# Causal chunked attention and a top-2 expert layer: stacked rows interleaved by head, maxima written into the query tile, weight and token loads reordered

**Trace summary.** The page is one execution under the profiler, slowest core; times in us unless marked ns, Lnnn a source line. Parts: engine busy times, 40 slices in busy tenths (PEclk is TensorE's granted clock), DMA queues, the critical chain, the costliest instruction groups (busy, mean ns, idle before and its releaser), DMA issues.

```text
span 185.4 us, 3118 instructions; the slowest of 8 cores (180.2 to 185.4 us)
## 1 busy us (share of the span) xinstructions
PE 163.0 (88%) x991; PEld 103.7 (56%) x991; DVE 112.2 (61%) x425; ACT 104.3 (56%) x203; POOL 54.0 (29%) x104
## 2 busy tenths in 40 slices
PE   6989888985498999989979889899999999999960
PEld 5677766462246565575654545655666565566520
DVE  7389788775138877767599616065644808744231
ACT  8898597461528657574364676913384546354111
POOL 7776075221346275231134423300020000300002
PEclk9999999999659999999999999999999999999995
DMA  4525836998200202000000000254200034540001
GB/s 88 167 62 160 262 97 207 281 293 271 83 0 19 72 0 85 4 0 0 0 4 0 2 0 4 57 174 146 84 0 0 0 103 129 151 135 0 0 0 57
DMA packets 8688, 14.81 MB, mean 80 GB/s; under 512 B 1680, under 2 KB 2960, under 8 KB 8416
## 3 DMA queue, kind: packets, MB, share of 16 engines
q1 hardware_dynamic: 8672, 14.61, 26.5%
HBM read 10.51 MB, written 3.70 MB: 77 GB/s over the span
## 4 chain that ended last, share of the span: by engine, by line
PE 49%; issue 16%; DMA 9%; ACT 8%; SPq 7%; DVE 5%; POOL 3%; POOLq 1%; ACTq 0%; DVEq 0%
PE ps L770 10%; PE ps L755 9%; PE ps L875 8%; DMA sbc<-w_in 7%; PE ps L858 6%; PE ps L725 5%; SPq L491 3%; DMA stacks<-y1l 2%; ACT probs L1005 2%; SPq L514 2%; PE ps L901 2%; ACT q_full L995 2%; POOL y1l L622 1%; DVE ps L1140 1%; PE ps L793 1%
## 5 line engine op out<-in xcount | busy, mean ns | idle before, releaser
L1140 DVE CUSTOM_DVE_ANT_0 ps<-ps,neg 128x512 f32<-128x512 f32 (+3 forms) x128 | 60.2, 514 | 23.9 <-PE ps L725 23.2
L1005 ACT ACTIVATE probs<-ps 128x512 f32<-128x512 f32 (+1 forms) x96 | 47.6, 530 | 24.7 <-PE ps L755 24.5
L755 PE MATMUL ps<-q_full,k_head 128*128 128x512 f32 (+3 forms) x128 | 40.5, 365 | 7.6 <-ACT probs L1005 4.4
L603 POOL TENSOR_SCALAR_AFFINE_SELECT probs<-probs 128x128 f32<-128x128 f32 x64 | 24.7, 408 | 58.6 <-ACT probs L1005 58.6
L725 PE MATMUL ps<-k_head,q_base 128*128 128x512 f32 (+3 forms) x128 | 37.5, 336 | 0.8 <-DVE q_base L1129 0.8
L755 PEld LDWEIGHTS ps<-q_full,k_head 128*128 128x128 f32 x128 | 23.2, 193 | 24.1 <-ACT probs L1005 15.3
L1045 ACT ACTIVATE hs<-ps,packed 128x512 f32<-128x512 f32 x32 | 21.9, 690 | 24.4 <-PE ps L858 24.1
L1250 DVE TENSOR_TENSOR hs<-hs,sbc 128x512 f32<-128x512 f32 x32 | 21.3, 688 | 22.3 <-ACT hs L1045 15.0
L875 PE MATMUL ps<-hs,w 128*128 128x512 f32 x64 | 31.9, 595 | 0.0
L770 PE MATMUL ps<-probs,v_aug 128*32 128x256 f32 (+2 forms) x384 | 27.3, 367 | 0.7 <-POOL probs L603 0.7
L725 PEld LDWEIGHTS ps<-k_head,q_base 128*128 128x128 f32 x128 | 22.5, 194 | 2.2 <-DVE q_base L1129 1.2
(11 more groups left out here) (124 smaller groups left out, 166.0 us busy)
## 6 DMA issues: line engine op xcount, KB each, us to landing
sbc<-shares SPq DMA_DIRECT2D x16, 256.0 KB, 3.3
stacks<-y1h SPq DMA_DIRECT2D x8, 256.0 KB, 3.3
k_head<-stacks SPq DMA_DIRECT2D x24, 48.0 KB
q_base<-stacks SPq DMA_DIRECT2D x24, 48.0 KB
stacks<-y1l SPq DMA_DIRECT2D x4, 256.0 KB, 3.9
w<-w_in SPq DMA_DIRECT2D x1, 1024.0 KB, 9.3
sbc<-w_in SPq DMA_DIRECT2D x1, 1024.0 KB, 13.1
wqk<-wqk_in SPq DMA_DIRECT2D x4, 128.0 KB, 3.5
```

The lines of the kernel that those rows point to most:

```text
L603: G.affine_select(out=v, in_=v, compare_op=ALU.is_ge, fill=0.0, base=0, pattern=pattern, channel_multiplier=-1).then_inc(causal, 1)
L755: mm = nc.tensor.matmul(score_bank(n)[:, at:at + T - P * i], k_head[:, GH * g + j, P * i:P * i + P], q_full[:, (NG * b + g) % 2, P * i:T], ...
L1005: A(probs[:, gg % 2, j, at:at + width], score_bank(n)[:, 0:width], ACT.Exp).then_inc(exp_done, 1)
L1140: ins = V.tensor_tensor_reduce(scores, scores, neg[:, T - P * (i + 1):T], 1.0, MASKED, ALU.add, ALU.max, smax[:, GH * g + j, i:i + 1])
```

**Old kernel.**

| | before |
|---|---|
| time, median of 3 runs | 186.8 us (185.68 to 190.38) |
| profiled execution, its own time | 187.13 us |
| its span, slowest core (core 2) | 185.4 us |
| spans of the eight cores | 180.2 to 185.4 us |
| core 2: span, mean granted clock | 185.4 us, 0.970 |
| core 6: span, mean granted clock | 180.2 us, 0.996 |
| core 2, granted clock from 50 to 58 us | 0.70 |
| core 6, granted clock from 50 to 58 us | 1.00 |
| busy on core 2: PE, DVE, ACT, POOL | 88%, 61%, 56%, 29% |
| core 2, 16 to 60 us: longest PE wait | 4.4 us, for ACT's exponentials (L1005) |

**Task.**

```python
q = (x @ Wq.T + bq).reshape(B, T, H, D)          # k, v alike
scores = einsum('bqhd,bkhd->bhqk', q, k) * attn_scale[0]
scores = where(mask, -inf, scores)               # _chunk_mask, chunks of 64
out = einsum('bhqk,bkhd->bqhd', softmax(scores), v).reshape(B, T, C)
x = layernorm(x + out @ Wo.T + bo)
probs = softmax(x @ Wg); top_vals, top_idx = top_k(probs, 2)   # renormalised
h = relu(einsum('ebsd,edh->ebsh', xm, W1) + b1)
y = einsum('ebsh,ehd->ebsd', h, W2) + b2         # summed with the top-2 shares
x = layernorm(x + y)
```

**Patch.** Row r of head j goes from partition 32j + r to partition 4r + j: the four heads of a group are interleaved, 96 data rows first, then 8 maximum rows (two for each head) in partitions 96 to 103. Each of the eight groups has a query tile of its own. The maxima are turned into eight rows by four small matmuls, and ScalarE writes these eight rows into the query tile itself; the copy of the query tile by TensorE and the second tile are gone. A stacked query tile read back from memory is one transfer in place of four. Key weights are reordered by VectorE and query weights by ScalarE as it scales them. GpSimd no longer zeroes the maxima's tile and a query tile, and zeroes rows 96 to 127 of six query tiles instead. The load of the first weights stands alone in slot 6; token rows come in slots 18 and 36, the second weights in slot 44; the split of the first weights starts at slot 28.

```diff
 SPLIT = 3
+LANES = GH * D
+DATA = SPLIT * LANES
+MAXIMA = DATA + 2 * GH
 EPS = 1e-5
...
     put(57, "place_v", 1, 1)
-    put(6, "load_w2")
     put(6, "load_w1")
+    put(18, "load_x", 0)
+    put(36, "load_x", 1)
+    put(44, "load_w2")
     for i in range(W_PIECES):
-        put(24 + 8 * i, "split_high", i)
-        put(26 + 8 * i, "split_low", i)
-    put(30, "residual_in", 0)
-    put(45, "residual_in", 1)
+        put(28 + 8 * i, "split_high", i)
+        put(30 + 8 * i, "split_low", i)
+    put(35, "residual_in", 0)
+    put(56, "residual_in", 1)
     def mix(b, slots):
...
         group_of = sb("group_of", [P, NG])
+        row_of = sb("row_of", [P, GH])
         one_rows = sb("one_rows", [P, GH])
+        scaled_q = sb("scaled_q", [P, NG, P])
+        stacked_k = sb("stacked_k", [P, STACKED_GROUPS, P])
         wvo = sb("wvo", [P, 2, P])
...
         high = sb("high", [P, 3, T], F32R)
-        q_base = sb("q_base", [P, 3, T], F32R)
+        queries = sb("queries", [P, B * NG, T], F32R)
         k_head = sb("k_head", [P, HEADS, T], F32R)
-        q_full = sb("q_full", [P, 2, T], F32R)
         smax = sb("smax", [P, HEADS, NT])
-        nmax = sb("nmax", [P, 2, NT, P], F32R)
+        nmax = sb("nmax", [P, 2, NT, 2 * GH], F32R)
         probs = sb("probs", [P, 2, GH, HALF_EXP])
...
             return stack_done, n + 1 - sum(stacked_on_pool(m) for m in range(n))
-        def rows_of(j):
-            return slice(ROWS * j, ROWS * j + ROWS)
+        def rows_of(j, end=DATA):
+            return slice(j, end, GH)
         def run(stages, slot):
...
         shares = nc.dram_tensor("shares", (B, E, T), F32, kind="Internal").ap()
-        stacks = nc.dram_tensor("stacks", (B, 2, NG * GH, SPLIT, D, T), F32, kind="Internal").ap()
+        stacks = nc.dram_tensor("stacks", (B, 2, NG, SPLIT, LANES, T), F32, kind="Internal").ap()
         block = ctx.enter_context(nc.Block())
...
             sp.dma_start(wqk[:, 0], wqk_in[0]).then_inc(wqk_loaded[0], 16)
-            sp.dma_start(packed[:, 0:BV], packed_in[:, 0:BV]).then_inc(columns_loaded, 16)
+            permuted = packed_in.rearrange("(j r) c -> r j c", r=ROWS)
+            sp.dma_start(packed[:, 0:BV], permuted[:, :, 0:BV]).then_inc(columns_loaded, 16)
             sp.dma_start(xT[:, 0, :], xT_in[0]).then_inc(xT_loaded[0], 16)
...
             for g in range(NG):
-                sp.dma_start(bias_in[GH * D * g:GH * D * (g + 1), :],
-                             packed_in.rearrange("(j r) c -> j r c", r=ROWS)[:, 0:D, BQ:BQ + 2 * NG]).then_inc(own_bias_loaded, 16)
+                sp.dma_start(bias_in[LANES * g:LANES * (g + 1), :],
+                             permuted[0:D, :, BQ:BQ + 2 * NG]).then_inc(own_bias_loaded, 16)
             sp.dma_start(packed[:, BV:PACKED], packed_in[:, BV:PACKED]).then_inc(packed_loaded, 16)
...
             def load_w1():
-                sp.dma_start(x_tok[:, 0], x_in[0]).then_inc(x_loaded[0], 16)
                 sp.dma_start(w1, w1_in).then_inc(w1_loaded, 16)
-                sp.dma_start(x_tok[:, 1], x_in[1]).then_inc(x_loaded[1], 16)
+            def load_x(b):
+                sp.dma_start(x_tok[:, b], x_in[b]).then_inc(x_loaded[b], 16)
             def place_keys(n):
...
                 for j in range(GH):
-                    r, h = rows_of(j), GH * g + j
+                    r, h = rows_of(j, MAXIMA), GH * g + j
                     if n or j not in PLACED_ON_SCALAR:
...
                 for j in range(GH):
-                    sp.dma_start(k_head[ROWS * j:ROWS * j + SPLIT * D, GH * g + j, :].bitcast(F32),
-                                 stacks[b, 1, GH * g + j].rearrange("s d t -> (s d) t")).then_inc(keys_in[GH * g + j], 16)
+                    sp.dma_start(k_head[rows_of(j), GH * g + j, :].bitcast(F32),
+                                 stacks[b, 1, g].rearrange("s (d j) t -> j (s d) t", j=GH)[j]).then_inc(keys_in[GH * g + j], 16)
                 sp.wait_ge(stack_out[2 * b], 16 * SPLIT)
-                if n < 3:
-                    sp.wait_ge(stack_zeroed, 1)
-                else:
-                    sp.wait_ge(sm_done, UNITS * GH * (n - 2))
-                    sp.wait_ge(mr_done, n - 2)
-                for j in range(GH):
-                    sp.dma_start(q_base[ROWS * j:ROWS * j + SPLIT * D, n % 3, :].bitcast(F32),
-                                 stacks[b, 0, GH * g + j].rearrange("s d t -> (s d) t")).then_inc(queries_in[g], 16)
+                sp.dma_start(queries[0:DATA, n, :].bitcast(F32),
+                             stacks[b, 0, g].rearrange("s r t -> (s r) t")).then_inc(queries_in[g], 16)
             def spread(b):
...
                 read_stack(n)
-            stages = {"load_w2": load_w2, "load_w1": load_w1, "write_stack": write_stack, "read_stack": read_stack,
+            stages = {"load_w2": load_w2, "load_w1": load_w1, "load_x": load_x, "write_stack": write_stack, "read_stack": read_stack,
                       "spread": spread, "store": store}
...
                             base=0, pattern=[[-1, P]], channel_multiplier=1).then_inc(mask_set, 1)
-            G.memset(nmax[:, :, :, :].bitcast(F32), 0.0).then_inc(nmax_set, 1)
             link(G.memset(v_aug[:, :, :, :], 0.0))
...
             G.tensor_tensor(own_bias[:, 0:1], own_bias[:, 0:1], packed[:, SCALE:SCALE + 1], ALU.mult).then_inc(own_bias_set, 1)
-            for w in range(2):
-                G.tensor_copy(own[:, w, :].rearrange("p (g j d) -> p g j d", g=NG, d=D),
-                              wqk.rearrange("p g w (j r) -> p g w j r", r=ROWS)[:, :, w, :, 0:D]).then_inc(own_copied, 1)
-            G.memset(q_base[:, 2, :].bitcast(F32), 0.0).then_inc(stack_zeroed, 1)
+            G.tensor_copy(own[:, 0, :].rearrange("p (g r) -> p g r", g=NG), scaled_q[:, :, 0:LANES]).then_inc(own_copied, 1)
+            G.tensor_copy(own[:, 1, :].rearrange("p (g d j) -> p g d j", g=NG, j=GH),
+                          wqk[:, :, 1, :].rearrange("p g (j r) -> p g r j", r=ROWS)[:, :, 0:D, :]).then_inc(own_copied, 1)
+            pool.wait_ge(own_copied, 2)
+            G.memset(queries[DATA:P, STACKED_GROUPS:NG, :].bitcast(F32), 0.0).then_inc(queries_zeroed, 1)
+            pool.wait_ge(queries_zeroed, 1)
             G.memset(lgT[:, :], 0.0).then_inc(lgT_set, 1)
+            pool.wait_ge(lgT_set, 1)
+            G.memset(queries[DATA:P, NG:B * NG, :].bitcast(F32), 0.0).then_inc(queries_zeroed, 1)
+            pool.wait_ge(queries_zeroed, 2)
             def causal_head(n):
...
                 low = high[:, KEYS[gg % len(KEYS)] if w else QUERIES, :]
-                G.tensor_tensor(low if w else q_base[:, gg % 3, :], base[n % 2], low.bitcast(F32),
+                G.tensor_tensor(low if w else queries[:, gg, :], base[n % 2], low.bitcast(F32),
                                 ALU.subtract).then_inc(stack_pool_done, 1)
...
                 pe.wait_ge(xT_loaded[b], 16)
-                pe.wait_ge(wqk_loaded[g], 16)
-                if w == 0:
+                if w:
+                    pe.wait_ge(keys_stacked, g + 1)
+                else:
                     pe.wait_ge(wq_scaled_done, g + 1)
...
                 at = slice(half * T // 2, (half + 1) * T // 2)
-                mm = nc.tensor.matmul(qk_bank(n)[1][:, at], wqk[:, g, w, :], xT[:, b, at], start=True, stop=True)
+                mm = nc.tensor.matmul(qk_bank(n)[1][:, at], (scaled_q, stacked_k)[w][:, g, :], xT[:, b, at], start=True, stop=True)
                 if half == 1:
...
                     else:
-                        pe.wait_ge(queries_in[g], 16 * GH * (b + (g >= STACKED_GROUPS)))
+                        pe.wait_ge(queries_in[g], 16 * (b + (g >= STACKED_GROUPS)))
+                        pe.wait_ge(queries_zeroed, 1 + b)
                 if u == 0:
...
                     mm = nc.tensor.matmul(max_bank(n)[1][:, at:at + P * (i + 1)],
-                                          q_base[:, (NG * b + g) % 3, P * i:P * i + P],
+                                          queries[:, NG * b + g, P * i:P * i + P],
                                           k_head[:, h, 0:P * (i + 1)], start=True, stop=True, skip_group_check=True)
...
                 take("M", (rows_put, NG * b + g + 1))
-                nc.tensor.matmul(M, ident_r[:, :], q_base[:, (NG * b + g) % 3, :], start=True, stop=False)
                 for i in range(NT):
-                    mm = nc.tensor.matmul(M[:, P * i:P * i + P], nmax[:, g % 2, i, :], ident_r[:, :],
-                                          start=False, stop=(i == NT - 1))
+                    mm = nc.tensor.matmul(M[0:2 * GH, P * i:P * i + P], nmax[:, g % 2, i, :], ident_r[:, :],
+                                          start=True, stop=True)
                 mm.then_inc(mr_done, 1)
...
                     mm = nc.tensor.matmul(score_bank(n)[:, at:at + T - P * i], k_head[:, GH * g + j, P * i:P * i + P],
-                                          q_full[:, (NG * b + g) % 2, P * i:T], start=True, stop=True, skip_group_check=True)
```

(42 more changed lines are left out.)

**Forecast.** TensorE was taken to set the pace in the attention stage, broken by one stall for the first weights. Sum: 186.8 - 6.2 (stall, clock) - 2.5 (query copy) + 0.7 (start), about 179, taken as 179.5 us, range 176 to 183.3.

**Effect.** Slower: a run takes 5.4% more time than it did.

The changed kernel takes 197.93 us (median of 10 runs, 195.86 to 199.71); the kernel before, over 10 runs of its own on the same chips, 188.28 us. The ratio is 1.054, with a 95% interval of 1.048 to 1.060: slower by 5.4%. The profiled execution of the changed kernel took 199.6 us, one of its longer ones, with spans from 192.8 to 197.9 us. Readings of after are taken from core 0 (192.8 us) and set beside core 0 of before (181.3 us).

The account below looks back on a forecast made before the run.

Parts of the forecast that it names:

- fewer transfers free the queue a little: At the start, in the DMA queue: fewer transfers were to free it a little; no size was given.
- TensorE had waited for none of these data before: Start: group 1 keys and stacks of groups 2 and 3 come later; TensorE waited for none after 16 us, so 0 to 1 us.
- The first weights alone in their slot: Attention stage: load lands near 40 us, split starts near 47; stall and clock drop go, 5.2 us plus about 1 us gained.
- The copy of the query tile by TensorE: Between maxima and next scores: dropping eight copies of 493 ns, 3.9 us in all, was counted as 2 to 3 us gained.
- the four small matmuls keep their lengths: Matmuls of L739 that turn the maxima into rows: claimed unchanged in length, as these go by columns.
- GpSimd's later start: Before GpSimd's first stacking: changed memsets against 1.29 us of idle time, counted as a loss of 0 to 1 us.
- up to 1.6 us later: Start: claimed delay of the keys of group 1 and the stacks of groups 2 and 3, from GpSimd's memsets.
- The way to a slower kernel that was named: Groups 1 and 2: every-fourth-partition transfers and later stacking starve TensorE, stall plus clock drop, some 8 us; slower given 0.04.

**Why the prediction was wrong.**

**The measured outcome and its cause.** The forecast was 179.5 us (176 to 183.3) from 186.8, with 0.04 on slower; the kernel took 197.93 us, 5.4% more than the 188.28 us of before. The cause is the order in which the stacked rows lie in memory. Each 256 KB write of them named 16 blocks of 8 rows and now names 4 blocks of 32. The DMA share fell to 0.24 in the window of 16 to 24 us, where it was 0.77, and the last write of sequence 0 took 13.38 us in place of 3.88. With the blocks alone set back to 16 in the changed kernel that write took 3.28 us and the kernel 181.19 us; with 4 blocks alone in the kernel before it took 13.48 us and the kernel 211.08 us, against 187.64 us. That shows the cause from both sides, and the packet records show what the blocks do: with 4 blocks 4.2 packets are under way on average from 20 to 28 us and never more than 6, with 16 blocks some 16 while the writes run. The Trainium skill ("DMA: Bandwidth & Descriptors", section "Why a DMA increments its semaphore by 16 and not by 1") says that the slowest dimension of both sides sets how many of the 16 DMA engines a transfer uses, as the largest number up to 16 that divides it; 4 of 16 is 0.25, and the traces agree, with 0.24 in the changed kernel and 0.27 in the kernel before with 4 blocks, both from 16 to 24 us.

**The step that failed: "fewer transfers free the queue a little".** The prediction counted the reads (one in place of four) and the time GpSimd loses ahead of the writes. It took the writes themselves as unchanged, since their line is no part of the diff; only the declaration of the tensor they write to had changed its dimensions. No term of the sum stood for them. The clause is wrong for the reads too: four key reads of 0.70 us and one query read of 0.51 us hold SyncE's queue for 3.3 us in each group, where eight reads of 0.37 us held it for 2.9 us. And that TensorE had waited for none of these data before, the reason given for 0 to 1 us, told nothing of how late they could come: the read of the queries of group 2 was issued at 37.1 us in place of 23.1 us, 14 us later and not up to 1.6.

**How a slow write became 10 us.** ScalarE overwrites the rows that are being written out, for sequence 1, and waited 11.7 us for that; TensorE's program has sequence 1's projections in the first slots, so it stood for 6.2 us at one of them and for 3.8 us at the next matmul that waited for ScalarE, and the granted clock was 0.67 from 24 to 44 us. With rows of its own for sequence 1 the kernel was still at 199.43 us: TensorE then waited 10.5 us for the queries of group 2, which are read back from the same writes. So the late data alone are enough for the loss, without the shared rows. Later, sequence 1's writes of the changed kernel hold up the first weights, which land at 63.3 us, not near 40, and TensorE waits 2.6 us more.

**The first weights alone in their slot, 6.2 us expected.** The stall was read rightly, the size was too large. The new slots alone in the kernel before gave 183.59 against 187.64 us: 4.05 us. TensorE's wait of 2.4 and 4.4 us went on the two cores read, and from 41 to 58 us the granted clock was 1.00 on all eight. The term took all cores to come to the time of the one whose clock had not dropped, and that failed: in the profiled execution the clock dropped to 0.94 to 0.96 between 70 and 140 us on five cores, where it had been 1.00, and the spans still ran from 178.3 to 181.8 us. Why it drops there was not tested. The load did not become quick (8.3 and 10.2 us on two cores, where it had taken 13.1 and 11.2 us); it is issued with less ahead of it and asked for four slots later; it landed near 42.5 us on core 0, not near 40. In the changed kernel the gain could not show, as the slow writes pushed the load back by more than the slots gave.

**The copy of the query tile by TensorE, 2 to 3 us expected for leaving it out.** Putting the eight copies back into the kernel with 16 blocks cost 1.2 us (182.41 against 181.19, a difference that the intervals do not part), for 3.8 us of busy time at 481 ns each. Here the busy time of overlapping matmuls was not their price. It was also wrong that the four small matmuls keep their lengths: with 8 columns of weights in place of 128 they average 223 ns in place of 261 on core 0, once the stall is away.

**GpSimd's later start, 0 to 1 us expected.** About right: its first stacking came at 13.7 in place of 12.2 us, and moving 2.3 us of zeroing behind it took the kernel with 16 blocks from a ratio of 0.964 to 0.962, which cannot be told apart. The "up to 1.6 us later" is not what its rows add up to (0.95 + 1.81 - 0.53 us of memsets, less 1.29 us of idle time, is 0.94 us); the 1.5 us measured is near it all the same, so that figure is right by luck.

**The way to a slower kernel that was named**, transfers onto every fourth partition and the later stacking, for 187 to 190 us, had the right picture (TensorE starved at the early groups, then a lower clock), with the wrong cause. Neither makes the kernel slow: the one at 181.19 us has all of both. Without the write's layout the rest of the change ends inside the forecast range, at 181.19 us, in part by luck, as both gains in the sum were too large. Its gain of 6.4 us over the 187.64 us of that chip is more than the two priced gains together (4.05 + 1.2 us), and where the other microsecond or two come from stays open.

**What to carry to other kernels.**

When a tensor in memory is declared with other dimensions, read every transfer that touches it again, also those whose own line is unchanged: ask which dimension comes outermost on each side, and whether it has become smaller (here it went from 16 to 4, and the write from 3.9 to 13.4 us). Late transfers beside a low DMA share, here a quarter, are a sign of transfers that run on few engines; counting the packets under way at once tells whether it is so. That an engine did not wait for some data says nothing of how much later they may come. Where the order of rows is free, as in a sum over rows that both factors share, it can be chosen for the transfer.

**What the runs showed of the hardware that was not expected.**

Equal bytes from the same 128 partitions, 256 KB for each write, took 3.3 to 3.9 us as 16 blocks of 8 rows and 13.4 to 13.5 us as 4 blocks of 32, each for the last of six writes issued one behind the other. With 4 blocks some 4 packets were under way at once, at a DMA share of 0.26 and 87 GB/s from 20 to 28 us in the changed kernel; with 16 blocks some 16, at 0.97 and 325 GB/s from 20 to 24 us.

Other transfers issued behind such writes were slow as well: the 1 MB load of the first weights took 15.65 us behind writes of 4 blocks in the changed kernel, 15.4 us behind these and the second weights in the kernel before, and 9.1 us behind writes of 16 in the changed kernel. The issue of a write held SyncE's queue for up to 2.5 us with 4 blocks on core 0 of the changed kernel, and for 0.6 us with 16.
